# Last shared sum and last weight split behind the unit plan, unit 1 transposed early, two units scattered without pacing

## The chip, the core and the metric

The kernel runs on one core of a Trainium2 chip. The metric is the time of one launch in microseconds (us), the median over the runs. The engines are TensorE (PE), VectorE (DVE), ScalarE (ACT), GpSimd (POOL) and SyncE (SP), which here does nothing but issue DMAs and wait. Everything is float32. A product is made from three TensorE products of a high and a low part (`split3`): high by high, high by low, low by high.

## The reference

The input x has 16 batches of 512 tokens of 256 numbers. Each token is normalised, and three things are added up: x, a linear attention over the normalised rows, and a feed-forward block with a shared part and 16 routed experts, of which each token uses 4.

```python
xn = _layernorm(x)
# attention: Q, K = elu(.)+1;  context = (Q @ (K^T V)) / Z;  @ Wo.T + bo
combine = _route(xn, gate_weight)              # [tokens, 16], four entries per token, sum 2.5
up = einsum('th,ehi->eti', xn, expert_up)      # 16 experts, 256 -> 128
down = einsum('eti,eih->eth', silu(up), expert_down)
moe_out = einsum('te,eth->th', combine, down)
shared = silu(xn @ shared_up) @ shared_down    # 256 -> 512 -> 256
return x + attention(xn) + moe_out + shared
```

## The kernel before

There are two phases.

**The batch phase** runs over the 16 batches (`c`). For each batch the kernel normalises, transposes, computes keys, queries and the attention rows, the shared block in four slices, and the routing. POOL then scatters each normalised row with its weights four times, into the regions of the four experts that it goes to, in a table in HBM (`rows_by_expert`). One of the four copies (`scatter_first`, L497) also carries the second half of the row, the running sum of the token, which starts as x plus attention plus shared part. `shared_sum(c)` (L1012) adds the shared part to that half; it signals `y_summed`. In each batch one expert's weights are loaded and split as well: SP issues four DMAs (`load_set`, L365 to L367), DVE subtracts the last row (`set_shape`, L824), ACT writes the high part (`set_high`, L611), DVE the low part (`set_low`, L830). There is one landing buffer, `w_raw`, so `load_set(i)` waits until `set_low(i-1)` has been done.

**The unit phase** works on 143 units of 256 rows of one expert each. Which expert and which rows a unit has depends on the routing, so DVE first computes a plan (`count_units`, `plan_units`, `plan_rows`: some fifty small instructions, one behind the other). The plan ends in `u_tab` (L1134). PE turns it with four products into a bank (L1434, L1436; `plan_turned`), DVE copies it to SBUF as integers and packs the expert numbers into 24 words (L1225 to L1231; `plan_ready`). SP, PE, ACT and DVE wait for `plan_ready`; the last three then load the 24 words into registers (`load_experts`), and SP loads row numbers and waiting values word by word (L323).

A unit then goes through these steps:

- SP loads its rows (`load_rows`, L425) up to seven units ahead, and its running sums (`load_sums`, L435) up to four ahead. For unit 7 or so it waits until the last batch's scatters have landed (L424). `load_sums` waits until the scatters of earlier units that touch the same tokens have landed (L434); at `u >= 8` also for the buffer.
- PE transposes the rows (`turn_rows`, L1445) into a bank, ACT copies the high part (`rows_high`, L698), DVE the low part (`rows_low`, L1244).
- ACT copies the up weights of the unit's expert into a fixed buffer (`stage`, L708). For unit 0 this waits for all weights: `set_lo` at 20.
- PE makes the up product (`fu_done`), ACT silu and its high part (L718, L723), DVE the low part (L1267), PE the down product (`fd_done`), DVE adds it to the sums (`sum_up`, L1256; `y_ready`), and POOL scatters the new sums back (L574).

All order is written out by hand: each engine has its own list of instructions, and semaphores join them. POOL's two scatters of a unit are paced: the first waits for the down product of the next unit, the second for the up product of the unit three further on.

Of the kernel before, what the change touches and what calls it, by code (L numbers as in the profile page):

```python
# [21 lines left out]
def attention_and_routed_ffn(  # L22
# [17 lines left out]
    B, S, D = x.shape  # L40
    E, _, I = expert_up.shape
    T = B * S
    KD = D // P
    SUB = S // P
    GE = E // N_GROUP
    SH = shared_up.shape[1] // I
# [8 lines left out]
    UNITS = TOP_K * T // UR + E - 1  # L55
# [24 lines left out]
    with ExitStack() as ctx:  # L80
# [377 lines left out]
        def _(pool):  # L458
# [106 lines left out]
            for u in range(UNITS):  # L565
                pool.wait_ge(y_ready, u + 1)
                pool.wait_ge(id_ready, u + 1)
                pool.wait_ge(added[u % CLS], adds_until(u - CLS) if u >= CLS else PRIMED)
                for tile in range(2):
                    if tile == 0:  # L570
                        pool.wait_ge(fd_done, min(u + 2, UNITS))
                    else:
                        pool.wait_ge(fu_done, min(u + 4, UNITS))
                    G.indirect_dma_start(  # L574
                        out=half_rows[:, :], in_=f_y[u % YB][:, tile], in_offset=None,
                        out_offset=bass.IndirectOffsetOnAxis(ap=f_id[:, u % YB, tile:tile + 1], axis=0)
                    ).then_inc(added[u % CLS], 16)

        @block.scalar
        def _(act):  # L580
# [131 lines left out]
            for u in range(2):  # L712
                stage(u)
                rows_high(u)
            for u in range(UNITS):
# [12 lines left out]
        def _(dve):  # L728
# [408 lines left out]
            for c in range(B):  # L1137
# [35 lines left out]
                if not after:  # L1173
# [18 lines left out]
                    attention_rows(c)  # L1192
                    set_low(c + SH - 1)
                    plan_units()
                    dve.wait_ge(attn_ready, SUB * B)
                    shared_sum(c)
                    break
# [24 lines left out]
            plan_rows()  # L1222
            set_shape(SH + E - 1)
            dve.wait_ge(plan_turned, 1)
# [5 lines left out]
            planned()  # L1230
            V.tensor_copy(packed, packed_f).then_inc(plan_ready, 1)  # L1231
            set_low(SH + E - 1)

# [39 lines left out]
        def _(pe):  # L1273
# [176 lines left out]
            experts = load_experts(mybir.EngineType.PE)  # L1450
            turn_rows(0)
            for u in range(UNITS + 1):
                if u < UNITS:
# [6 lines left out]
                             f_l[u % 4][:, h].rearrange("p s t -> p (s t)")) for h in range(KD)]).then_inc(fu_done, 1)  # L1460
                if u == 0:
                    turn_rows(1)
                if u + 2 < UNITS:
# [42 lines left out]
```

## Time and profile before

| | us |
|---|---|
| median of 3 runs | 861.25 (861.08 to 861.83) |
| the profiled execution, its own time | 863.48 |
| its span, first to last instruction | 861.5 |
| PE busy in the span | 743.8 (86%) |
| DVE busy | 697.8 (81%) |
| POOL busy | 575.7 (67%) |
| DMA moved | 202.16 MB, mean 235 GB/s |

The batch phase takes the first 445 us, the plan lies between 446 and 460 us, the unit phase takes the rest. The page's second part has the span in 40 slices of 21.5 us: PE is busy nine tenths or more until slice 20, and the DMA engines are at six tenths or less until then; from slice 23 on the DMA engines are at nine tenths or more, and PE at seven or eight. So the bound is another in each phase. The time of the profiled execution is a little more than its span, since some of a launch lies before the first and behind the last instruction.

### The profile page before, as it was taken

Reading aid. Unit: us, or ns where it says so; the run is one execution under the profiler, and the core shown is the slowest. Engines: PE = TensorE matmul, PEld = TensorE weight load, DVE = VectorE, ACT = ScalarE, POOL = GpSimd, SP = SyncE. Lnnn points to the kernel's source line nnn. Section 1 sums busy time; section 2 is a strip of 40 time slices with the busy share of each in tenths; the row PEclk is TensorE's granted clock in tenths of the full one; section 3 lists DMA queues with packets and bytes.
Section 4 is the critical chain, followed back from the end, with each engine's and each line's share of the span. In section 5 each row is a group of like instructions: output and inputs, shape, how many; then the busy total and the mean of one; then the engine's idle time right before and its main releaser. Section 6 shows DMA issues by size and latency. Waiting matters only on the chain.

```text
span 861.5 us, 19903 instructions
## 1 busy us (share of the span) xinstructions
PE 743.8 (86%) x5264; PEld 678.1 (79%) x5264; DVE 697.8 (81%) x2390; ACT 565.6 (66%) x1142; POOL 575.7 (67%) x581
## 2 busy tenths in 40 slices
PE   4999999999999999999864987878888887888940
PEld 4899999999999999999863877777777776777830
DVE  5989999999999999999974887778777877787850
ACT  4876677776678676677512776767766776776730
POOL 1046667766677766776655677777777777777770
PEclk9999999999999999999985999999999999999985
DMA  6145544555545534433326999999999999999999
GB/s 175 68 145 209 197 147 173 198 185 206 183 151 183 192 135 150 153 116 127 114 99 237 285 327 336 328 321 329 342 311 333 337 333 317 336 331 332 328 313 304
DMA packets 142317, 202.16 MB, mean 235 GB/s; under 512 B 16176, under 2 KB 117184, under 8 KB 142208
## 3 DMA queue, kind: packets, MB, share of 16 engines
q1 hardware_dynamic: 114144, 116.47, 43.5%
q0 software_dynamic: 28064, 84.43, 25.5%
q8 instruction: 45, 0.74, 0.4%
q14 instruction: 64, 0.52, 0.2%
HBM read 104.19 MB, written 105.04 MB: 243 GB/s over the span
## 4 chain that ended last, share of the span: by engine, by line
PE 52%; DMA 22%; DVE 9%; issue 6%; POOL 3%; SPq 2%; ACT 1%; DVEq 1%; POOLq 0%; ACTq 0%
PE bank_a L316 24%; PE bank_y L316 11%; PE bank_x L316 11%; DMA rows_by_expert<-xn,f_id 10%; DMA x_in<-rows_by_expert 6%; DMA xn<-rows_by_expert 5%; POOL rows_by_expert L574 3%; DVE xn L1256 2%; PE bank_a L1445 2%; PE bank_a L1289 2%; DVE hs_l L1267 1%; SPq L435 1%; PE bank_x L1348 1%; SPq L323 1%; ACT xt_h L698 1%
## 5 line engine op out<-in xcount | busy, mean ns | idle before, releaser
L574 POOL DMA_INDIRECT rows_by_expert<-xn,f_id x286 | 278.0, 972 | 96.1 <-issue 55.2
L491 POOL DMA_INDIRECT rows_by_expert<-xn,slots_now x192 | 193.2, 1006 | 112.8 <-issue 45.2
L698 ACT CAST xt_h<-bank_a 128x512 fp32r<-128x512 f32 x143 | 83.9, 586 | 70.7 <-PE bank_a L1445 64.2
L1244 DVE TENSOR_TENSOR xt_l<-bank_a,xt_h 128x512 fp32r<-128x512 f32 x143 | 98.1, 686 | 25.6 <-ACT xt_h L698 24.7
L316 PE MATMUL bank_y<-ws,hs_h 128*128 128x256 f32 x512 | 95.7, 284 | 1.4 <-DVE hs_l L996 1.4
L497 POOL DMA_INDIRECT rows_by_expert<-xn,slots_now x64 | 79.8, 1247 | 22.8 <-issue 13.6
L316 PE MATMUL bank_x<-xt_h,ws 128*128 128x512 f32 x256 | 93.3, 406 | 1.0 <-DVE beyond L955 1.0
L316 PEld LDWEIGHTS bank_y<-ws,hs_h 128*128 128x128 f32 x512 | 82.2, 191 | 4.5 <-DVE hs_l L996 1.6
L718 ACT ACTIVATE hid<-bank_x 128x256 f32<-128x256 f32 x143 | 54.8, 383 | 40.4 <-PE bank_x L316 37.4
L316 PE MATMUL bank_y<-ws,hs_l 128*128 128x256 f32 x256 | 73.1, 285 | 0.0
L1445 PE MATMUL bank_a<-ident,xn 128*128 128x128 f32 x288 | 47.8, 291 | 23.4 <-DMA xn<-rows_by_expert 22.6
L316 PE MATMUL bank_a<-we,hs_h 128*128 x288 | 63.0, 311 | 5.3 <-DVE hs_l L1267 1.9
L651 ACT ACTIVATE k_f<-bank_a,minus_one 128x256 f32<-128x256 f32 x64 | 30.4, 474 | 55.7 <-PE bank_a L316 53.9
L316 PE MATMUL bank_y<-we,hs_h 128*128 x284 | 61.2, 308 | 6.4 <-issue 3.9
L316 PE MATMUL bank_x<-xt_h,k_h 128*128 128x256 f32 x288 | 64.9, 287 | 1.9 <-DVE xt_l L1244 1.9
L1445 PE MATMUL bank_a<-ident,x_in 128*128 128x128 f32 x284 | 44.8, 280 | 23.5 <-DMA x_in<-rows_by_expert 23.3
L1256 DVE SCALAR_TENSOR_TENSOR xn<-bank_a,w,xn 128x256 f32<-128x256 f32 x144 | 62.5, 475 | 0.4 <-PE bank_a L316 0.3
L316 PE MATMUL bank_x<-xt_h,k_l_p 128*128 128x256 f32 x284 | 62.2, 282 | 0.0
L1256 DVE SCALAR_TENSOR_TENSOR xn<-bank_y,w,xn 128x256 f32<-128x256 f32 x142 | 61.6, 474 | 0.0
L1267 DVE TENSOR_TENSOR hs_l<-hid,hs_h 128x256 fp32r<-128x256 f32 x143 | 59.6, 417 | 0.7 <-ACT hs_h L723 0.7
L316 PEld LDWEIGHTS bank_a<-we,hs_h 128*128 128x128 f32 x288 | 45.6, 192 | 16.7 <-issue 15.7
L723 ACT CAST hs_h<-hid 128x256 fp32r<-128x256 f32 x143 | 58.5, 409 | 0.1
(279 smaller groups left out, 2387.6 us busy)
## 6 DMA issues: line engine op xcount, KB each, us to landing
xn<-rows_by_expert SPq DMA_DIRECT2D x215, 272.0 KB
x_in<-rows_by_expert SPq DMA_DIRECT2D x71, 272.0 KB
rows_by_expert<-spare SPq DMA_DIRECT2D x22, 544.0 KB, 5.4
x_in<-in_L_attn_x_dram SPq DMA_DIRECT2D x16, 512.0 KB, 3.9
out_dram<-rows_by_expert SPq DMA_DIRECT2D x8, 1024.0 KB, 13.9
rows_by_expert<-xn,f_id POOLq DMA_INDIRECT x286
rows_by_expert<-xn,slots_now POOLq DMA_INDIRECT x256
w_raw<-in_L_ffn_expert_up_dram SPq DMA_DIRECT2D x32, 64.0 KB
```

Of the source, the lines that this page charges most:

```text
L316: last = nc.tensor.matmul(dst, a, b, start=start and k == 0, stop=stop and k == n - 1, skip_group_check=mixed)
L491: G.indirect_dma_start(out=half_rows[:, :], in_=xn[:, c % NB, s, 0:RW], in_offset=None, out_offset=bass.IndirectOffsetOnAxis(ap=slots_now[ ...
L497: G.indirect_dma_start(out=by_expert[:, :], in_=xn[:, c % NB, s, :], in_offset=None, out_offset=bass.IndirectOffsetOnAxis(ap=slots_now[:, ...
L574: G.indirect_dma_start(out=half_rows[:, :], in_=f_y[u % YB][:, tile], in_offset=None, out_offset=bass.IndirectOffsetOnAxis(ap=f_id[:, u % ...
L651: S_.activation(k_f[:, s, :], A[s][:, 0:D], ACT.Exp, bias=minus_one[:, 0:1])
L698: S_.copy(f_h[u % 4], A[u % 2][:, :].rearrange("p (c s t) -> p c s t", c=KD, s=2)).then_inc(fx_hi, 1)
L718: S_.activation(f_hid[u % 2], X[u % 2][:, 0:UR], ACT.Silu).then_inc(fs_done, 1)
L723: S_.copy(f_hh[u % 2], f_hid[u % 2]).then_inc(fh_hi, 1)
L1244: V.tensor_tensor(f_l[u % 4], A[u % 2][:, :].rearrange("p (c s t) -> p c s t", c=KD, s=2), f_h[u % 4].bitcast(F32), ALU.subtract).then_inc ...
L1256: last = V.scalar_tensor_tensor(out=y, in0=f_dn[u % 2][tile][:, 0:D], scalar=w2[:, u % 4, tile:tile + 1], in1=y, op0=ALU.mult, op1=ALU.add)
L1267: V.tensor_tensor(f_hl[u % 2], f_hid[u % 2], f_hh[u % 2].bitcast(F32), ALU.subtract).then_inc(fh_lo, 1)
L1445: last = T_.transpose(A[u % 2][:, (2 * h + tile) * P:(2 * h + tile + 1) * P], f_rows[u % RB][:, tile, h * P:(h + 1) * P], ident[:, :])
```

## The change

Four places differ. On DVE, the last batch's `set_low` (the split of the last but one weight, index `SH + E - 2`) and `shared_sum` go from the middle of the plan to behind it, between `plan_rows` and the wait for the turned plan; the last weight's `set_shape` goes from there to behind `plan_ready`. On PE, unit 1 is transposed ahead of the first up product. On ACT, the weights of units 0 and 1 are staged ahead of the high parts of their rows. On POOL, the scatters of units 0 and 1 are no longer paced.

```diff
@@ gpsimd: the scatters of the unit phase
                 for tile in range(2):
-                    if tile == 0:
-                        pool.wait_ge(fd_done, min(u + 2, UNITS))
-                    else:
-                        pool.wait_ge(fu_done, min(u + 4, UNITS))
+                    if u >= 2:
+                        if tile == 0:
+                            pool.wait_ge(fd_done, min(u + 2, UNITS))
+                        else:
+                            pool.wait_ge(fu_done, min(u + 4, UNITS))
@@ scalar
             for u in range(2):
                 stage(u)
+            for u in range(2):
                 rows_high(u)
@@ vector: the last batch, and the plan
                     attention_rows(c)
-                    set_low(c + SH - 1)
                     plan_units()
-                    dve.wait_ge(attn_ready, SUB * B)
-                    shared_sum(c)
                     break
...
             plan_rows()
-            set_shape(SH + E - 1)
+            dve.wait_ge(attn_ready, SUB * B)
+            shared_sum(B - 1)
+            set_low(SH + E - 2)
             dve.wait_ge(plan_turned, 1)
...
             V.tensor_copy(packed, packed_f).then_inc(plan_ready, 1)
+            set_shape(SH + E - 1)
             set_low(SH + E - 1)
@@ tensor
             turn_rows(0)
+            turn_rows(1)
             for u in range(UNITS + 1):
...
-                if u == 0:
-                    turn_rows(1)
```

On VectorE, at the end of the plan, the rows read so before (`we` is the expert weights, `w_raw` the raw one, `u_tab` the plan's table, `q_f` the place of its integer copy):

```order
L1134 TENSOR_SCALAR u_tab<-u_class_n 128x4x2
L824 TENSOR_TENSOR w_raw<-w_raw,up_last 128x256
L1225 CAST q_f<-bank_a 7x256
L1226 TENSOR_TENSOR q_f<-bank_a,place 1x144
L1229 TENSOR_REDUCE q_f<-q_f 1x24
L1231 CAST q_f<-q_f 1x24
L830 TENSOR_TENSOR we<-w_raw,we 128x512
```

and so now (every line number is two or one higher):

```order
L1136 TENSOR_SCALAR u_tab<-u_class_n 128x4x2
L1014 TENSOR_TENSOR xn<-bank_y,xn 128x4x256
L832 TENSOR_TENSOR we<-w_raw,we 128x512
L1226 CAST q_f<-bank_a 7x256
L1227 TENSOR_TENSOR q_f<-bank_a,place 1x144
L1230 TENSOR_REDUCE q_f<-q_f 1x24
L1232 CAST q_f<-q_f 1x24
L826 TENSOR_TENSOR w_raw<-w_raw,up_last 128x256
L832 TENSOR_TENSOR we<-w_raw,we 128x512
```

The shared sum and the first of the two weight splits now stand between the table and its integer copy, where the last weight's subtraction stood; that one stands behind the four instructions that make the plan ready.

On TensorE, at the start of the unit phase, before:

```order
L1445 MATMUL bank_a<-ident,xn 128x128 x4
L316 MATMUL bank_x<-xt_h,k_h 128x256
L316 MATMUL bank_x<-xt_l,k_h 128x256
L316 MATMUL bank_x<-xt_h,k_h 128x256 x2
L316 MATMUL bank_x<-xt_l,k_h 128x256
L316 MATMUL bank_x<-xt_h,k_h 128x256
L1445 MATMUL bank_a<-ident,xn 128x128 x8
L316 MATMUL bank_x<-xt_h,k_h 128x256
```

and now:

```order
L1447 MATMUL bank_a<-ident,xn 128x128 x8
L316 MATMUL bank_x<-xt_h,k_h 128x256
L316 MATMUL bank_x<-xt_l,k_h 128x256
L316 MATMUL bank_x<-xt_h,k_h 128x256 x2
L316 MATMUL bank_x<-xt_l,k_h 128x256
L316 MATMUL bank_x<-xt_h,k_h 128x256
L1447 MATMUL bank_a<-ident,xn 128x128 x4
L316 MATMUL bank_x<-xt_h,k_h 128x256
```

Unit 1's four transposes went from between the two up products to ahead of the first; between them only unit 2's are left.

## Rows read from the trace of the kernel before

**Rows 1.** DMA and clock by stretch: busy of the engines, PEclk, DMA share, GB/s.

```profile
474.00:475.00 1.00, 1.00 (x9) 1.00 (x9) 1.00 (x4) 0.15 (x2) 0.00 (x0) 0.81 1.10 370
475.00:480.00 5.00, 4.66 (x37) 4.20 (x36) 3.91 (x13) 4.38 (x11) 2.54 (x3) 1.00 0.89 250
...
485.00:490.00 5.00, 4.54 (x37) 4.08 (x36) 4.19 (x14) 4.06 (x9) 3.78 (x5) 1.00 0.67 198
...
515.00:850.00 335.00, 266.83 (x1975) 236.00 (x1973) 247.19 (x744) 220.08 (x491) 248.73 (x257) 0.97 0.99 329
```

**Rows 2.** Timeline of DVE through the plan: start, duration, instruction, idle before it.

```profile
445.44 0.68 DVE L830 TENSOR_TENSOR we<-w_raw,we 128x512 fp32r<-128x512 f32 x1
446.04 0.42 DVE L1053 TENSOR_TENSOR k_f<-x_in,n_units 128x256 f32<-128x256 f32 x1
...
450.14 1.22 DVE L1012 TENSOR_TENSOR xn<-bank_y,xn 128x1024 f32<-128x1024 f32 x1
451.28 0.16 DVE L1087 TENSOR_SCALAR u_tab<-u_ended 128x2 f32<-128x2 f32 x1
...
456.24 0.42 DVE L824 TENSOR_TENSOR w_raw<-w_raw,up_last 128x256 f32<-128x256 f32 x1
...
458.30 0.41 DVE L1225 CAST q_f<-bank_a 7x256 uint32<-7x256 f32 x1 [1.64 <-PE bank_a L1436]
...
459.29 0.17 DVE L1231 CAST q_f<-q_f 1x24 uint32<-1x24 f32 x1
```

**Rows 3.** Timeline of PE at the plan and at the first units.

```profile
456.39 0.59 PE L1434 MATMUL bank_a<-ident,u_tab 128*7 128x128 f32 x2 [10.45 <-DVE u_tab L1134]
...
463.71 1.12 PE L1445 MATMUL bank_a<-ident,xn 128*128 128x128 f32 x4 [5.44 <-DMA xn<-rows_by_expert]
466.23 0.58 PE L316 MATMUL bank_x<-xt_h,k_h 128*128 128x256 f32 x1 [1.40 <-DVE xt_l L1244]
...
467.67 1.91 PE L1445 MATMUL bank_a<-ident,xn 128*128 128x128 f32 x8
470.13 0.58 PE L316 MATMUL bank_x<-xt_h,k_h 128*128 128x256 f32 x1 [0.55 <-DVE xt_l L1244]
...
479.67 0.51 PE L316 MATMUL bank_y<-we,hs_h 128*128 x2 [0.19 <-issue]
```

**Rows 4.** Timeline of SP's issues, 446 to 488 us.

```profile
446.15 0.80 SPq L365 DMA_DIRECT2D w_raw<-in_L_ffn_expert_up_dram  x2
...
447.47 0.43 SPq L367 DMA_DIRECT2D up_last<-in_L_ffn_expert_up_dram  x1
...
460.59 2.29 SPq L425 DMA_DIRECT2D xn<-rows_by_expert  x4
...
480.34 0.42 SPq L425 DMA_DIRECT2D xn<-rows_by_expert  x1
487.03 0.37 SPq L435 DMA_DIRECT2D xn<-rows_by_expert  x1
```

**Rows 5.** DMA traffic, 444 to 454 us, in 40 slices of 0.25 us.

```profile
GB/s 0 0 0 122 383 52 0 0 0 0 0 0 76 158 55 317 424 126 348 115 133 157 100 89 148 250 296 174 18 0 174 366 18 0 0 139 383 35 0 0
```

**Rows 6.** Timeline of ACT, 455 to 480 us.

```profile
456.69 0.62 ACT L611 CAST we<-w_raw 128x512 fp32r<-128x512 f32 x1 [15.16 <-DVE w_raw L824]
461.65 0.62 ACT L708 CAST k_h<-we 128x512 fp32r x1 [4.34 <-issue]
464.86 0.58 ACT L698 CAST xt_h<-bank_a 128x512 fp32r<-128x512 f32 x1 [2.59 <-PE bank_a L1445]
```

**Rows 7.** Timeline of POOL at the first units, and of DVE's first addition.

```profile
466.63 0.96 POOL L497 DMA_INDIRECT rows_by_expert<-xn,slots_now  x1 [0.30 <-issue]
476.85 0.98 POOL L574 DMA_INDIRECT rows_by_expert<-xn,f_id  x1 [9.26 <-PE bank_y L316]
...
481.92 0.96 POOL L574 DMA_INDIRECT rows_by_expert<-xn,f_id  x1 [0.30 <-DVE f_id L1250]
...
474.29 0.87 DVE L1256 SCALAR_TENSOR_TENSOR xn<-bank_a,w,xn 128x256 f32<-128x256 f32 x2
```

## The prediction

> **What bounds the kernel now.** I read three views in this order. First the busy shares by stretch: from 515 to 850 us the 16 DMA engines are busy 0.99 of the time and PE 267 of 335 us [rows 1]. So the unit phase is bound by the DMA engines, and a faster engine there gives nothing. What can be won is time in which the DMA engines have too little to do near its start: 0.33 of the stretch 485 to 490 us (1.65 us) and 0.11 of 475 to 480 us (0.55 us) [rows 1].
>
> Second, SP's issues, to see why the DMA engines starve: between 480.34 and 487.03 us SP issues nothing, because the next load of running sums (unit 8, the first that needs the results of earlier units) waits until the scatters of units 0 to 2 have landed [rows 4].
>
> Third, POOL and PE, to see what makes those scatters late: POOL issues the first one at 476.85 us after waiting 9.26 us, although DVE finished unit 0's sums at 474.29 + 0.87 = 475.16 us; then it goes back to back, four scatters in 481.92 - 476.85 = 5.07 us, 1.27 us each [rows 7]. So in this stretch POOL is the slow link, and what counts is when its chain starts.
>
> **The plan's path (DVE).** Before, the split of the last but one weight costs the plan 446.04 - 445.44 = 0.60 us and the shared sum 451.28 - 450.14 = 1.14 us [rows 2]. Both go, so PE turns the table 1.74 us earlier, at 456.39 - 1.74 = 454.65 us [rows 3]. PE's turning and its hand-over last 458.30 - 456.39 = 1.91 us, and in it DVE now has 1.14 + 0.60 = 1.74 us of work [rows 2, 3]: hidden, with 0.2 us to spare. The integer copy starts at about 456.6 and the plan is ready at 459.46 - 1.74 = 457.7 us. The shared sum's own readers, POOL's last four scatters, start the last one at 466.63 us, one after another behind earlier scatters [rows 7], so the later sum costs them nothing.
>
> **SP.** The load of the last weight waits for the split that was moved. SP issued its four DMAs from 446.15 to 447.90 us, right behind that split [rows 4]; now the split ends at about 456.45, and they are issued from there to 458.2 us, past the moment at which the plan is ready. So SP starts on the unit phase 0.5 us after `plan_ready`, not with it. From `plan_ready` to the first row load took 460.59 - 459.46 = 1.13 us, and the load landed 463.71 - 460.59 = 3.12 us later [rows 3, 4]. Now: 458.2 + 1.13 + 3.12 = 462.45 us, 1.26 us earlier than before.
>
> **The last weight is what is late next.** Its landing is not in a row by itself. The traffic that began behind 446.15 us is over by 451.0 us at the latest, and the last 0.75 us of it looks like one of POOL's scatters, whose pulses stand at 451.6 and 452.9 us too [rows 5]: a landing 4.05 to 4.85 us after the first issue, now 460.5 to 461.3 us. I take 460.5, since the scatters return every 1.27 us. Then DVE's subtraction (0.45 us to ACT's start) and ACT's 0.62 us follow [rows 2, 6], so ACT is free at 461.6 us. Only then does ACT load the expert words, which took 461.65 - 459.46 = 2.19 us [rows 2, 6]: 463.8 us. Two staging copies of 0.5 to 0.62 us put unit 0's high part at 464.8 to 465.0 us, against 464.86 us before [rows 6]. With the later landing it is 465.8 us. So unit 0's up product stays at 466.2 us (range 466.1 to 467.2); what the plan won is eaten by the last weight.
>
> **Unit 1 ahead of the first product.** Before, the second up product started 470.13 - 466.23 = 3.90 us behind the first: unit 1's transposes came in between, and then ACT's and DVE's parts, with PE idle for 0.55 us at the end [rows 3]. Now unit 1's parts are made while the first product runs, and the second follows after that product (467.67 - 466.23 = 1.44 us) and four transposes (1.12 us) [rows 3]: 2.56 us. It starts at 468.8 us, 1.34 us earlier. From there to DVE's first addition it was 474.29 - 470.13 = 4.16 us [rows 3, 7]; kept, unit 0's sums are ready at 473.8 us.
>
> **Unpaced scatters.** POOL can issue 0.3 us behind the sums: before at 475.45 us, in place of 476.85 us [rows 7]. That is 1.4 us more, so its first scatter is at 474.1 us, 2.75 us earlier. Unit 2 is still paced: its first scatter needs the fourth down product, which began at 479.67 us and takes about 1 us [rows 3]; moved by 1.34 us that is 479.3 us, and with POOL's 0.3 us it is 479.6 us, against 481.92 us: **2.3 us earlier**. SP's release goes from 487.03 to about 484.7 us.
>
> **The sum.** Read from POOL's chain it is 2.3 us. Read from the DMA engines it is the idle time that is filled, 1.65 + 0.55 = 2.2 us. I take 2.2 us of the profiled execution's 863.48 us: 861.3 us. The median of the runs shown is 2.23 us below that execution's time, so for the median 861.25 - 2.2 = **859.0 us**. The parts that are costed at nothing: the shared sum and split (cover: PE's turning; uncovered 1.74 us), the last weight's subtraction and split behind the plan (cover: the row load, 0.1 us short), the extra DMA traffic of a third of a megabyte at 456 to 461 us instead of 446 to 451 us (cover: idle DMA engines).
>
> **Rivals.**
>
> *The DMA engines take most of it back: 860.4 us.* From 474 to 475 us they are already at 1.10 [rows 1], and scatters that come 2.3 us earlier go among the loads that are in flight, so both land later. Also SP must wait for the last batch's scatters, which end with POOL's instruction at 466.63 us [rows 7], and that does not move; so its earlier start may be gone by then. If only half of the hole at 485 to 490 us closes, 0.8 us is won. For it speaks the share above 1; against it the 0.89 of the next five microseconds. The Trainium skill ("DMA: Bandwidth & Descriptors", Issuing engines are not separate DMA queues) says that DMAs issued from SP and from POOL all run on the same 16 engines and interleave; the trace agrees so far, as shares of over 1 stand only where both issue. By that rule the sum could not pass the idle time.
>
> *TensorE's clock rises earlier: 857.6 us.* At the start of the unit phase the granted clock is 0.50, PE has idle gaps of 1.40 and 0.55 us between its first groups [rows 3], and the clock rises to 1.00 (2.4 GHz) only within 474 to 475 us (0.81) [rows 1]. The second unit came 3.90 us behind the first at the low clock, while POOL needs 2 x 1.27 = 2.53 us for a unit [rows 3, 7]. With the gaps gone the rise may come one unit earlier, which brings the chain forward by up to 1.4 us more, if the DMA engines find room for it: 2.2 + 1.4 = 3.6 us won. The Trainium skill ("TensorE: Matmul & The Clock Gate", What's actually happening) says that the throttled state is the default and that activity releases it. The trace agrees in that the clock rose after PE's work became unbroken. The opposite also counts: if the clock still rises at 474.4 us, TensorE's work up to there is a fixed amount, and part of the 1.34 us is lost; that belongs to the first rival's time.
>
> *The last weight is late: slower, 863 us.* Its 0.32 MB now share the DMA engines with POOL's scatters and with the first row loads (from 459.3 us). Unit 0's product stands 5.7 us behind the landing. The point from which it decides is 2.3 us of delay, a landing at 462.8 us; with three row loads of 272 KB ahead of its last bytes at 360 GB/s it would be 2.3 us late, and only with a wait of some 4 us (landing 464.5) does the kernel lose 1.8 us. Against it: landings took 4.05 to 4.85 us, and here 6.3 or more are needed [rows 5].
>
> **How the numbers follow.** Forecast (858.2 to 860.0): 0.45. Earlier clock: 0.15. Most taken back, or nothing changed: 0.30. Late weight or another loss: 0.10. A measurement of this kernel can tell about 0.2%, 1.7 us, from no change. Faster by more than that, below 859.5 us: most of the forecast (0.38), the early clock, and a twentieth from the next: 0.58. Within 0.2%: 0.32. Slower: 0.10. The range 857.2 to 861.5 us reaches from the early clock to no gain at all.
>
> **What would show it.** In the profile after: the table turned at 454.6 us and the integer copy at 456.6 without a wait for DVE; SP's weight DMAs from 456.4 to 458.2 and the first row load at 459.3; ACT's first staging copy near 463.8, with the wait in front of it on the last weight; the up products at 466.2 and 468.8 us; POOL's first unit scatter at 474.1 and its fifth at 479.6; SP's pause ending at 484.7 and a share near 1 in 485 to 490 us. It would be wrong if the pause ends earlier but the DMA share falls elsewhere, or if the first up product is later than 467.2 us.

## The result, and the profile after

The changed kernel is faster: 860.39 us median of 17 runs (857.99 to 863.19) against 862.66 us of the kernel before on the same chips (17 runs, 860.71 to 865.35). The ratio is 0.9972, 95% interval 0.9961 to 0.9984, which is 1.4 to 3.4 us, 2.4 us in the middle. The forecast was 2.2 us. The three runs shown ahead of the prediction had a median of 861.25 us; over 17 runs it is 1.4 us higher, so the gain is read from the ratio and not from 861.25. All ratios are of fast runs, so the one slow run on record, 2603.46 us of the masked kernel before, is in none of them.

The profiled execution of the changed kernel has a span of 857.6 us against 861.5 us. Of these 3.9 us, about 1.0 us was there before the edits begin: the last of the attention rows starts at 443.67 us, where before it started at 444.65 us, and up to there both programs are the same. So all places below are counted from that start ("from the last attention rows"); by that count the span ends at 413.9 us, before at 416.9 us.

VectorE through the plan (start, duration, instruction, idle before it), changed kernel:

```profile
443.67 0.88 DVE L1030 SCALAR_TENSOR_TENSOR xn<-bank_a,rz,x_in 128x256 f32<-128x256 f32 x2
...
453.52 1.21 DVE L1014 TENSOR_TENSOR xn<-bank_y,xn 128x1024 f32<-128x1024 f32 x1
454.65 0.74 DVE L832 TENSOR_TENSOR we<-w_raw,we 128x512 fp32r<-128x512 f32 x1
455.58 0.41 DVE L1226 CAST q_f<-bank_a 7x256 uint32<-7x256 f32 x1 [0.18 <-PE bank_a L1438]
...
459.73 0.46 DVE L826 TENSOR_TENSOR w_raw<-w_raw,up_last 128x256 f32<-128x256 f32 x1 [2.86 <-DMA up_last<-in_L_ffn_expert_up_dram]
```

Beside [rows 2]: from the start of the subtraction to the integer copy it was 2.06 us before, 0.42 us of them the subtraction and 1.64 us wait. It is 2.06 us again, and now the shared sum and the split stand in them and 0.18 us of wait is left. The last row is the subtraction of the last weight, whose landing is now waited for.

SP's issues and its waits, changed kernel:

```profile
455.42 0.80 SPq L365 DMA_DIRECT2D w_raw<-in_L_ffn_expert_up_dram  x2
...
458.71 2.29 SPq L425 DMA_DIRECT2D xn<-rows_by_expert  x4
...
468.18 0.81 SPq L435 DMA_DIRECT2D xn<-rows_by_expert  x1
473.55 0.37 SPq L425 DMA_DIRECT2D x_in<-rows_by_expert  x1
476.66 0.38 SPq L435 DMA_DIRECT2D xn<-rows_by_expert  x1
...
484.20 0.37 SPq L435 DMA_DIRECT2D xn<-rows_by_expert  x1
...
SPq L424 <- DMA rows_by_expert<-xn,slots_now: 4.3, 1, 4.3
```

The last row (who waited for whom: us in total, times, longest) is from the stretch 465 to 486 us, and is SP's only wait for another engine's work or a DMA in it. So SP stands for 4.3 us at the rows of unit 7, until the last batch's scatters have landed (473.55 us). Before, it stood there for 0.6 us, and for 2.3 and 2.2 us ahead of unit 8's sums:

```profile
SPq L323 <- DMA rows_by_expert<-xn,f_id: 2.3, 1, 2.3
SPq L434 <- DMA rows_by_expert<-xn,f_id: 2.2, 1, 2.2
SPq L424 <- DMA rows_by_expert<-xn,slots_now: 0.6, 1, 0.6
```

In the changed kernel unit 8's sums are issued at 484.20 us with no wait for unit scatters any more. From the last attention rows that is 40.5 us, before it was 42.4 us [rows 4].

TensorE and POOL, changed kernel:

```profile
462.00 2.24 PE L1447 MATMUL bank_a<-ident,xn 128*128 128x128 f32 x8 [6.46 <-DMA xn<-rows_by_expert]
464.98 0.58 PE L316 MATMUL bank_x<-xt_h,k_h 128*128 128x256 f32 x1 [0.74 <-DVE xt_l L1246]
...
467.14 0.56 PE L316 MATMUL bank_x<-xt_h,k_h 128*128 128x256 f32 x1
...
472.43 0.96 POOL L575 DMA_INDIRECT rows_by_expert<-xn,f_id  x1 [4.97 <-DVE xn L1258]
...
478.51 0.96 POOL L575 DMA_INDIRECT rows_by_expert<-xn,f_id  x1 [1.19 <-PE bank_y L316]
```

The second up product starts 2.16 us behind the first, where it was 3.90 us [rows 3]. POOL waits 4.97 us in place of 9.26 us [rows 7], and then for unit 0's sums and not for a pace.

The stretches (PE, PEld, DVE, ACT, POOL busy, then PEclk, DMA share, GB/s), changed kernel:

```profile
469.00:470.00 1.00, 1.00 (x5) 0.65 (x5) 0.24 (x2) 0.57 (x2) 0.00 (x0) 0.51 1.08 261
470.00:471.00 1.00, 1.00 (x10) 1.00 (x10) 0.72 (x2) 1.00 (x3) 0.00 (x0) 1.00 0.92 320
...
475.00:480.00 5.00, 4.72 (x38) 4.26 (x37) 4.17 (x14) 3.50 (x9) 3.10 (x4) 1.00 0.73 229
...
485.00:490.00 5.00, 4.67 (x37) 4.21 (x37) 4.05 (x13) 4.01 (x11) 3.78 (x5) 1.00 1.06 378
...
515.00:850.00 335.00, 267.39 (x1957) 238.29 (x1956) 246.19 (x739) 218.54 (x487) 246.94 (x254) 0.95 0.99 329
```

Beside [rows 1]: the hole of the DMA engines at 485 to 490 us is closed (1.06), but 475 to 480 us has become emptier (0.73 for 0.89), behind the place where SP stood at unit 7. The long stretch behind is as it was, 0.99. Since the two spans are shifted by 1 us, here is the DMA share once more, counted from the last attention rows:

| us from the last attention rows | 10-15 | 15-20 | 20-25 | 25-30 | 30-35 | 35-40 | 40-45 | 45-50 |
|---|---|---|---|---|---|---|---|---|
| before | 0.30 | 0.65 | 1.05 | 1.01 | 0.87 | 1.03 | 0.70 | 0.96 |
| changed | 0.56 | 0.82 | 1.01 | 1.00 | 0.66 | 1.01 | 1.05 | 1.04 |

From 30 to 45 us the idle time went from 2.0 to 1.4 us only. From 10 to 20 us it went from 5.3 to 3.1 us; about 1 us of that is the last weight's 0.32 MB, which is loaded there now (an estimate, at the 329 GB/s of the long stretch).

### The profile page after: what moved, and what is told of

Its sections match the earlier page's. It is cut to its first block, busy times and chain, and to the rows that moved or that the text cites. A ratio compares the mean times of both kernels' runs of the same rounds, so it can differ in the third digit from the quotient of the medians.

```text
span 857.6 us, 19901 instructions
## 1 busy us (share of the span) xinstructions
PE 745.2 (87%) x5264; PEld 679.9 (79%) x5264; DVE 698.6 (81%) x2390; ACT 566.1 (66%) x1142; POOL 576.9 (67%) x581
## 3 DMA queue, kind: packets, MB, share of 16 engines
q0 software_dynamic: 28064, 84.43, 25.7%
## 4 chain that ended last, share of the span: by engine, by line
PE 57%; DMA 20%; DVE 8%; issue 5%; SPq 3%; POOL 3%; ACT 1%; DVEq 0%; POOLq 0%; ACTq 0%
PE bank_a L316 25%; PE bank_x L316 13%; PE bank_y L316 12%; DMA x_in<-rows_by_expert 7%; DMA rows_by_expert<-xn,f_id 7%; DMA xn<-rows_by_expert 5%; PE bank_a L1447 3%; POOL rows_by_expert L575 2%; PE bank_a L1291 2%; DVE xn L1258 1%; SPq L323 1%; SPq L435 1%; DVE hs_l L1269 1%; DMA rows_by_expert<-xn,slots_now 1%; PE bank_x L1350 1%
## 5 line engine op out<-in xcount | busy, mean ns | idle before, releaser
L1246 DVE TENSOR_TENSOR xt_l<-bank_a,xt_h 128x512 fp32r<-128x512 f32 x143 | 98.1, 686 | 21.7 <-ACT xt_h L699 20.8
L1447 PE MATMUL bank_a<-ident,xn 128*128 128x128 f32 x288 | 48.0, 292 | 24.4 <-DMA xn<-rows_by_expert 24.1
L316 PE MATMUL bank_y<-we,hs_h 128*128 x284 | 63.4, 316 | 6.7 <-issue 4.0
L1447 PEld LDWEIGHTS bank_a<-ident,xn 128*128 128x128 f32 x288 | 32.8, 146 | 33.3 <-DMA xn<-rows_by_expert 32.3
```

Of the source, the lines that this page charges most:

```text
L316: last = nc.tensor.matmul(dst, a, b, start=start and k == 0, stop=stop and k == n - 1, skip_group_check=mixed)
L1246: V.tensor_tensor(f_l[u % 4], A[u % 2][:, :].rearrange("p (c s t) -> p c s t", c=KD, s=2), f_h[u % 4].bitcast(F32), ALU.subtract).then_inc ...
L1447: last = T_.transpose(A[u % 2][:, (2 * h + tile) * P:(2 * h + tile + 1) * P], f_rows[u % RB][:, tile, h * P:(h + 1) * P], ident[:, :])
```

## The experiments

Each run is compared with the kernel before on its own chip. Repeated profiles of the same kernel agree within 1.3 us in the places at the start of the unit phase. They agree less well in the end of the span: three profiles of the changed kernel end at 413.2, 413.9 and 415.5 us from the last attention rows. So places are read from the profiles, and gains from the ratios, whose intervals are about 0.2% to either side. The places in one table, in us from the start of the last attention rows:

| kernel | plan ready | up 0 | up 1 | unit scatter 1st | 5th | rows of unit 7 | sums of unit 8 | ratio (95%) |
|---|---|---|---|---|---|---|---|---|
| before | 14.8 | 21.6 | 25.5 | 32.2 | 37.3 | 27.6 | 42.4 | |
| before, masked | 14.8 | 21.8 | 25.7 | 32.3 | 37.5 | 28.9 | 42.9 | 0.9999 (0.9979 to 1.0019) |
| changed | 13.2 | 21.3 | 23.5 | 28.8 | 34.8 | 29.9 | 40.5 | 0.9972 (0.9961 to 0.9984) |
| changed, masked | 13.2 | 21.0 | 23.1 | 28.4 | 34.4 | 28.8 | 40.1 | 0.9959 (0.9943 to 0.9976) |
| the same again | 13.1 | 20.9 | 23.1 | 27.8 | 34.4 | 29.4 | 40.8 | 0.9974 (0.9955 to 0.9994) |
| VectorE's edits alone | 13.1 | 20.9 | 24.8 | 30.1 | 35.3 | 28.6 | 40.3 | 1.0014 (0.9998 to 1.0030) |
| PE's and ACT's alone | 14.8 | 21.7 | 23.8 | 30.1 | 35.3 | 28.8 | 40.0 | 0.9990 (0.9974 to 1.0006) |
| POOL's alone | 14.8 | 21.7 | 25.6 | 30.9 | 37.3 | 28.8 | 42.2 | 0.9992 (0.9972 to 1.0012) |
| all but POOL's | 13.2 | 21.5 | 23.6 | 30.0 | 35.2 | 28.2 | 40.8 | 0.9992 (0.9980 to 1.0004) |
| the same again | 13.2 | 21.2 | 23.3 | 29.3 | 34.6 | 28.5 | 40.0 | 0.9976 (0.9957 to 0.9995) |
| weight steps back | 13.8 | 21.1 | 23.3 | 28.3 | 35.2 | 28.8 | 40.5 | 0.9983 (0.9964 to 1.0001) |
| 48 products of constants | 12.7 | 21.1 | 23.3 | 28.6 | 34.6 | 29.1 | 41.7 | 0.9956 (0.9936 to 0.9977) |
| words early | 13.1 | 22.1 | 24.2 | 29.5 | 35.5 | 29.6 | 39.7 | 0.9975 (0.9958 to 0.9993) |
| words early, 59 products | 12.8 | 21.2 | 22.5 | 27.1 | 33.8 | 29.7 | 39.9 | 0.9960 (0.9944 to 0.9976) |

**The control.** All further kernels carry one small edit, a mask on each value that SP waits against, which changes no value:

```diff
-            return fours[engine, i][-4 + u % 4]
+            return fours[engine, i][-4 + u % 4] & 0x1fff if i >= 2 else fours[engine, i][-4 + u % 4]
```

> The kernel before, with one addition that all the following runs carry: each value that SP waits against is masked to 13 bits first (it is below 4,600, so nothing changes in it), which adds one register instruction per wait, about five a unit. It is the control for the rest. SP issues a unit's two loads with 0.62 to 0.96 us between them and has 2.69 us for a unit, so both theories expect a ratio to before of 0.999 to 1.001. If it is above 1.002, SP's wait-to-issue time counts even in the stretch where the DMA engines are full.

Measured 862.0 us, ratio 0.9999. The mask delays the issue of unit 3's sums by 1.8 us (28.2 for 26.4) and unit 8's by 0.5 us, and no time shows for it, within 0.2%. In this kernel SP's own time for a unit's loads early in the phase is therefore not seen to count; unit 8's sums wait for unit scatters here too. But the mask brings SP later to unit 7 in all the kernels that follow, which matters for how their places are read.

> The changed kernel with the same mask. Both theories: 0.9972 as measured without it (0.996 to 0.9985). In the trace the same picture as in the changed kernel: POOL's first unit scatter near 472.4 to 473.5 us, TensorE's clock rising near 470 us, SP held for some 4 us by the last batch's scatters.

Measured 859.14 us, ratio 0.9959; the gain is there with the mask too. SP is held for only 1.5 us in all here, not 4, since with the mask it comes later to the wait; it is released at 28.8 us in place of 29.9. The other places came as expected: POOL's first unit scatter at 473.0 us in the trace, the clock rising at 470.7 us.

**Each engine's edits alone.** VectorE's:

```diff
-                    set_low(c + SH - 1)
                     plan_units()
-                    dve.wait_ge(attn_ready, SUB * B)
-                    shared_sum(c)
...
             plan_rows()
-            set_shape(SH + E - 1)
+            dve.wait_ge(attn_ready, SUB * B)
+            shared_sum(B - 1)
+            set_low(SH + E - 2)
...
+            set_shape(SH + E - 1)
             set_low(SH + E - 1)
```

> The kernel before (masked) with VectorE's edits alone: shared sum and last but one weight split behind the plan, last weight's subtraction behind plan_ready. Counted from the last attention rows, the plan is ready 1.75 us earlier (13.05 in place of 14.80 us). Theory A (the last weight eats what the plan won, so unit 0 gains at most 0.3 us, and unit 1 and the clock gain nothing): first up product at 21.3 to 21.8 us against 21.8, clock rise still near 29.6, end of the span 0 to 0.7 us earlier, ratio 0.999 to 1.0005. Theory B (the plan's path carries over): end 1.2 to 1.7 us earlier, ratio 0.9985 or less.

Measured 861.60 us, ratio 1.0014 (0.9998 to 1.0030): no gain, though the plan is ready 1.7 us earlier. Up 0 came 0.9 us earlier than in the control, more than expected. The expectation on the clock missed. It rose at 23.9 us and not near 29.6 us, although TensorE's gap ahead of up 0 was still there:

```profile
462.75 0.58 PE L316 MATMUL bank_x<-xt_h,k_h 128*128 128x256 f32 x1 [1.40 <-DVE xt_l L1244]
...
466.65 0.39 PE L316 MATMUL bank_x<-xt_h,k_h 128*128 128x256 f32 x1 [0.62 <-DVE xt_l L1244]
...
465.00:466.00 1.00, 1.00 (x6) 0.70 (x4) 0.10 (x1) 0.71 (x2) 0.56 (x1) 0.58 0.91 331
466.00:467.00 1.00, 0.38 (x4) 0.35 (x4) 0.98 (x3) 1.00 (x4) 0.00 (x0) 1.00 1.05 384
```

(Timeline of TensorE and stretches as above; the idle time ahead of a product stands in brackets; the granted clock is the third number from the end.) With both gaps of the kernel before, the clock was high 3 us behind the first up product, where before it took 8 us.

TensorE's and ScalarE's:

```diff
 turn_rows(0)
+turn_rows(1)
...
-                if u == 0:
-                    turn_rows(1)
...
             for u in range(2):
                 stage(u)
+            for u in range(2):
                 rows_high(u)
```

> The kernel before with TensorE's and ScalarE's edits alone: unit 1 transposed ahead of the first up product, and units 0 and 1 staged ahead of their high parts. Theory A (the two gaps of TensorE go, so the clock rises some 3 us earlier, and the unit chain comes forward): second up product about 2.2 to 2.6 us behind the first in place of 3.90, clock at 1.0 by 472 us in place of 474.4, POOL's fifth unit scatter 1.5 to 2.5 us earlier than 481.9, ratio 0.9975 to 0.999. Theory B (the gain comes from the plan's path): the same second product, but ratio 0.999 to 1.001, because SP and the DMA engines start no earlier.

Measured 860.92 us, ratio 0.9990 (0.9974 to 1.0006). The places came as theory A says: up 1 is 2.1 us behind up 0, the clock high by 26 us (470.2 us in the trace), the fifth scatter 2.2 us earlier. The ratio lies in both theories' ranges and does not tell them apart. But on the same chip the changed kernel with the mask was 1.8 us faster (859.14 us; 95% interval of the difference of the medians, from resampling the runs, 0.5 to 3.6 us), so this part alone is not the whole gain.

POOL's:

```diff
                 for tile in range(2):
-                    if tile == 0:
-                        pool.wait_ge(fd_done, min(u + 2, UNITS))
-                    else:
-                        pool.wait_ge(fu_done, min(u + 4, UNITS))
+                    if u >= 2:
+                        if tile == 0:
+                            pool.wait_ge(fd_done, min(u + 2, UNITS))
+                        else:
+                            pool.wait_ge(fu_done, min(u + 4, UNITS))
```

> The kernel before with the scatters of units 0 and 1 unpaced, nothing else. Theory A (POOL's chain is the slow link at the start of the unit phase, and the gain is the time by which it starts earlier): the first unit scatter moves from 476.85 to about 475.5 us, but unit 2's stays within 0.3 us of 481.9, since its pace is set by the down products, which do not move; the gain is small, ratio 0.9990 to 1.0005. Theory B (the pacing itself is most of the gain): ratio 0.9985 or less.

Measured 860.93 us, ratio 0.9992 (0.9972 to 1.0012), and in the trace just what theory A says: the first scatter is 1.4 us earlier, the fifth and the sums of unit 8 hardly move. Timeline of POOL:

```profile
472.24 0.96 POOL L575 DMA_INDIRECT rows_by_expert<-xn,f_id  x1 [7.93 <-DVE xn L1257]
...
475.34 0.96 POOL L575 DMA_INDIRECT rows_by_expert<-xn,f_id  x1 [0.88 <-DVE xn L1257]
...
478.66 0.96 POOL L575 DMA_INDIRECT rows_by_expert<-xn,f_id  x1 [1.10 <-PE bank_y L316]
```

Ahead of the third and the fifth scatter POOL waits, for unit 1's sums and for unit 2's pace, so what the first wins is lost again at 478.66 us. The ratio's interval holds both theories; what speaks for theory A is the trace.

**All but POOL's**, twice, the second time beside the changed kernel on one chip:

> The changed kernel (masked) with units 0 and 1 paced again, so VectorE's and TensorE's and ScalarE's edits without POOL's. Theory A (POOL's fifth unit scatter is set by the pace of unit 2 and the product chain): first scatter 1.5 us later than with all edits (about 30 us after the last attention rows), fifth within 0.5 us of 34.5, end within 0.5 us of the changed kernel's 413.2, ratio to before 0.996 to 0.998. Theory B (unpacing matters once the rest is early): fifth scatter and end 1 us or more later, ratio 0.998 or more.

Measured 859.55 us, ratio 0.9992 (0.9980 to 1.0004). The places are near theory A's (first scatter at 30.0 us, fifth at 35.2 us where 34.0 to 35.0 was expected, end at 413.3 us), but the ratio missed its range and lies in theory B's. On the same chip, though, VectorE's edits alone had 861.60 us, and the one difference between the two kernels is TensorE's and ScalarE's edits: they are worth 2.0 us here (0.6 to 3.0 us, by resampling as above).

> The changed kernel (masked) once more, on the same chip as the three that follow, since two chips gave its relatives ratios that lie up to 0.3% apart. Both theories: 0.996 to 0.998, and a profile like the one before: end 413 to 414 us after the last attention rows.

> The changed kernel (masked) with units 0 and 1 paced again, once more, now beside it on one chip. Theory A (unpacing is worth little): its median is within 0.6 us of the changed kernel's. Theory B (unpacing brings half of the gain, as the first run's 0.9992 against 0.9959 on another chip says): its median is 1.2 to 2.8 us above the changed kernel's, ratio 0.998 to 1.000.

Measured 860.07 us (0.9974) for the changed kernel and 860.59 us (0.9976) for the paced one: 0.5 us apart, within theory A's bound. The fifth scatter is 0.2 us apart there (34.4, 34.6). The first pair of ratios (0.9959, 0.9992) came from two chips, which may be the reason of their distance. With 12 runs of each, the 0.5 us can be anything from 2.7 us in favour of the unpaced scatters to 2.2 us against them, so their worth is not shown. The profiled end of the repeated changed kernel, 415.5 us, missed its expectation of 413 to 414.

**The weight steps back in their place**, which takes the last weight out of the start of the unit phase:

```diff
                     attention_rows(c)
+                    set_low(c + SH - 1)
                     plan_units()
...
-            set_low(SH + E - 2)
+            set_shape(SH + E - 1)
...
-            set_shape(SH + E - 1)
             set_low(SH + E - 1)
```

> The changed kernel (masked) with the two weight steps put back where they were before: the split of the last but one weight inside the plan and the last weight's subtraction between plan and table copy; the shared sum stays behind the plan. It costs the plan 0.60 us again, but SP has no weight to load at plan_ready and ScalarE no high part to make. Theory A (the last weight is what is late in the changed kernel): first up product at 20.3 to 20.8 us after the last attention rows against 21.0 with the weight late, the wait for the word load gone from between, the first row load 0.3 to 0.6 us earlier. By the chain the end is 0.2 to 0.7 us earlier, too little to show in a ratio (0.995 to 0.9975). Theory B (the weight is covered): first up product 0.5 us later than in the changed kernel, end the same or later.

Measured 859.64 us, ratio 0.9983 (0.9964 to 1.0001). The places speak against theory A: up 0 is at 21.1 us, no earlier than the masked changed kernel's 21.0 and 20.9. ScalarE has both weights staged early and then waits for TensorE's transposes, timeline of ScalarE:

```profile
458.67 1.14 ACT L709 CAST k_h<-we 128x512 fp32r x2 [3.19 <-issue]
462.50 0.59 ACT L699 CAST xt_h<-bank_a 128x512 fp32r<-128x512 f32 x1 [2.70 <-PE bank_a L1447]
```

What up 0 waits for is the landing of unit 0's rows, 18.3 to 18.6 us in the changed kernel with and without the late weight. The last weight is covered, but thinly. Here ScalarE's high part comes 1.15 us behind the transposes' start, and so it does in both masked profiles of the changed kernel. It is 1.62 us in the unmasked one, 1.50 and 1.40 us with all but POOL's edit, and 2.34 us in the kernel with early words below. So the late weight holds unit 0 up by 0 to 0.5 us, and once by 1.2 us.

**TensorE kept busy**, to ask what the low clock costs:

```diff
+            def idle_products(n):
+                for i in range(n):
+                    T_.matmul(X[1][:, :], ones_wide[:, :], ws[:, 0, 0, :], start=True, stop=True)
+
+            idle_products(30)
             pe.wait_ge(plan_made, 1)
...
+            idle_products(4)
             pe.wait_ge(plan_ready, 1)
+            idle_products(8)
             experts = load_experts(mybir.EngineType.PE)
+            idle_products(6)
```

> The changed kernel (masked), in which TensorE makes 48 products of constants with shared weights into a bank that is free, while it would wait for the plan and for the first rows: 30 ahead of turning the plan, 4 behind that, 14 around its load of expert words. Their results are overwritten by unit 1's up product. Theory A (the low clock at the start is part of what bounds the first units): granted clock 1.00 from the first up product on, up products 2.0 to 2.4 us apart from the start, POOL's fifth unit scatter 1 us or more earlier than 34.5, end another 0.5 to 1.5 us earlier, ratio 0.994 to 0.996. Theory B (from here on SP's wait for the last batch's scatters and the DMA engines set the start): the products come earlier, but the loads of sums for units 4 and 8 do not, and the end stays at 413.2 within 0.5 us.

Measured 857.32 us, ratio 0.9956 (0.9936 to 0.9977). But the clock was not high at the first products: it fell again at 20.5 us, behind a gap of 2.04 us ahead of the transposes, and rose at 27.3 us. The places are those of the changed kernel, up to unit 8's sums, which come at 41.7 us. So this run does not say what the low clock costs. Yet its time is 2.2 us below that of all but POOL's and 2.3 us below that of the weight steps back, on the same chip (intervals 0.3 to 3.9 us), and no place in the table says where that comes from.

**SP's words earlier**, and then, with more products of constants, both:

```diff
-            if u % 4 == 0:
+            if u % 4 == 0 and (engine, i, u) not in fours:
+                fours[engine, i, u] = True
...
+                if u >= ROWS_AHEAD and (u - (ROWS_AHEAD - SUMS_AHEAD)) % 4 == 0 and u - (ROWS_AHEAD - SUMS_AHEAD) < UNITS:
+                    for k in range(CLS):
+                        four_from(mybir.EngineType.SP, 2 + k, u - (ROWS_AHEAD - SUMS_AHEAD), PRIMED, PRIMED + 32 * UNITS)
                 if u < UNITS:
                     load_rows(u)
```

> The changed kernel (masked), in which SP loads the four table words that the waits of units 4, 8, 12, ... need one step earlier, ahead of that step's row load, and so ahead of the wait for the last batch's scatters in unit 7's case. The same number of loads in another place. Theory A (SP's wait for the last batch's scatters and the word loads behind it leave the DMA engines short between 28 and 33 us after the last attention rows): unit 4's sums are issued 1.2 to 2 us earlier (29.5 to 30.5 in place of 31.4 to 33), the share of that stretch rises, end 0.5 to 1.5 us earlier, ratio 0.3 to 1.5 thousandths below the changed kernel's. Theory B (the DMA engines are full, what is issued earlier only queues): same issue times, but end within 0.4 us.

Measured 861.01 us, ratio 0.9975, no better than the changed kernel beside it (860.07 us, 0.9974). Unit 4's sums do go 1.2 us earlier (30.7 for 31.9), unit 8's 1.1 us earlier (39.7 for 40.8), which theory B did not expect. The end does not follow (415.2 for 415.5 us), as theory B has it. The test is not clean, since in this profile unit 0's up product came 1.1 us later, behind the last weight.

> The kernel of the run before with TensorE's products of constants as well, 59 of them: 30 and 4 around turning the plan, 22 around the load of expert words, and 3 between the first transposes and the first up product, where the kernel with 48 of them lost the clock again. Theory A (the low clock bounds the first units): clock 1.00 from before the first up product on, second product 2.3 us or less behind the first, third at 25 us or earlier against 26.5, POOL's fifth unit scatter at 33.8 or earlier, end 0.5 us or more below the run before. Theory B (rows, SP and the DMA engines set the pace from here): the products come earlier, the loads of sums for unit 8 and the end do not.

Its further edit is TensorE's of the run with 48 products, with `idle_products(14)` in place of `idle_products(6)` and `idle_products(3)` behind `turn_rows(1)`. Measured 859.60 us, ratio 0.9960 (0.9944 to 0.9976). Here the granted clock is 1.00 throughout, timeline and stretches:

```profile
456.00:462.00 6.00, 5.45 (x27) 4.09 (x26) 1.29 (x3) 2.21 (x5) 4.47 (x6) 1.00 0.80 252
462.00:466.00 4.00, 3.15 (x23) 2.38 (x21) 2.61 (x7) 2.53 (x8) 2.86 (x3) 1.00 0.91 306
...
462.81 0.39 PE L316 MATMUL bank_x<-xt_h,k_h 128*128 128x256 f32 x1 [0.34 <-DVE xt_l L1250]
...
464.10 0.36 PE L316 MATMUL bank_x<-xt_h,k_h 128*128 128x256 f32 x1
...
468.74 0.96 POOL L579 DMA_INDIRECT rows_by_expert<-xn,f_id  x1 [3.27 <-DVE xn L1262]
```

The products are 1.29 us apart, the first unit scatter is at 27.1 us, the fifth at 33.8 us, all earlier than in any other kernel, and unit 8's sums stay at 39.9 us. The low clock therefore costs the products something and unit 8's sums nothing. What it costs in time is open: the run is 1.4 us below the same kernel without the products (861.01 us), with an interval from 2.9 us less to 0.2 us more. The kernels with products of constants have the lowest median on their chip both times (857.32 against 859.55 to 861.60; 859.60 against 860.07 to 861.01). But their ratios' intervals overlap the changed kernel's, so neither is shown to be the better version.

**What follows.** Unit 8's sums are issued at 42.2 to 42.9 us in the kernel before and with POOL's edit alone, and at 39.7 to 40.8 us in every other kernel but the one with 48 products (41.7), whether the fifth scatter is at 33.8 or at 35.5 us. So there is something like a floor near 40 us, which VectorE's edits alone reach, and TensorE's alone too. The traces point at SP's own chain: the rows of unit 7 at 28.2 to 29.9 us, and from there the issues and word loads to unit 8, 10.1 to 12.6 us. In the changed kernel's three traces SP waits for no unit scatter between the two.

That this chain is the bound is argued and not tested. For it speaks that ahead of unit 8's sums SP waits for unit scatters only in the kernel before (4.5 us), the same masked, POOL's alone (1.7 us) and the first profile of all but POOL's (1.2 us). But the last batch's scatters hold SP at unit 7 for 4.3 us only without the mask. With it that wait is 0.9 to 1.8 us in the changed kernel and most of its relatives, 0.3 us with the words early, and none at all with PE's and ACT's alone, POOL's alone and all but POOL's. There SP simply comes to unit 7 at 28.2 to 28.8 us, since the mask has slowed it. So the floor of the masked kernels is in part the mask's.

What is not settled is how the time follows from the places. VectorE's edits alone reach the floor and their ratio is 1.0014, with an interval that ends at 1.0030 on one side and 0.9998 on the other; TensorE's alone reach it too and have 0.9990; all together have 0.9972 (0.9959 and 0.9974 masked). The three parts' ratios add up to 0.4 thousandths of gain, and all together give 2.6 to 4.1, but each of the three is known to 1.6 or 2 thousandths only, so these sums do not show that the parts need each other. The comparisons on one chip say more. TensorE's and ScalarE's edits bring 2.0 us (0.6 to 3.0) where VectorE's are in place, and VectorE's and POOL's together bring 1.8 us (0.5 to 3.6) where TensorE's and ScalarE's are. So the runs speak for a gain from more than one edit; how it divides between VectorE's and POOL's stays open.

## Why the prediction was right or wrong, step by step

- **The size.** 2.2 us forecast, 2.4 us measured (1.4 to 3.4). Right in number, and partly by luck: neither of the two sums that gave 2.2 us came out as it was made, as the last three points show.
- **The plan's path.** Right to 0.2 us: the table is turned 10.0 us from the last attention rows, 1.74 us earlier, and the integer copy follows at 11.9 us, 1.74 us earlier, with a wait of 0.18 us where 0.2 us were left over. The plan is ready 1.6 us earlier, as the packing's last copy took 0.31 us where it had taken 0.17 us.
- **SP and the first row load.** Expected 1.26 us earlier; it was issued 0.9 us earlier and landed 0.7 us earlier (18.33 for 19.06). The term of 1.13 us from `plan_ready` to the first row load was too small behind the weight's issues: 458.71 us is 1.52 us behind their end at 457.19 us.
- **The last weight is what is late next.** The landing was sized right, 4.3 us behind the first issue at 455.42 us. The step's conclusion, that the weight eats what the plan won, mostly fell: with the weight out of the way up 0 was no earlier than in the masked changed kernel, and only in the unmasked profile did the weight hold it up, by 0.5 us. The term that was mis-sized is ScalarE's word load, put at 2.19 us; it took 1.74 us in the changed kernel, and 1.3 us with the mask. Up 0 was expected to stay where it was and came 0.3 us earlier (0.8 to 0.9 us with the mask).
- **Unit 1 ahead of the first product.** Right in kind. The second up product stands 2.16 us behind the first, expected 2.56 us. The transposes and products overlap in the trace (the second product starts 0.71 us behind the start of the 1.06 us of transposes), so the sum of their durations was too long.
- **The clock.** The forecast left it where it was and gave a chance of 0.15 to an earlier rise. It rose 26.3 us from the last attention rows, 3.4 us earlier than before. So that half of the rival came true. The rival's mechanism, that the rise follows from the closed gaps, is neither shown nor refuted. In the three profiles with the gaps open and the plan as it was the clock rose at 29.5 to 30.7 us, and with the gaps closed alone at 26.0 us. But with VectorE's edits alone, and the gaps open, it rose at 23.9 us. Its price of 1.4 us is open as well: with the clock high throughout unit 8's sums were no earlier, and the time was 1.4 us less, not clear of noise.
- **Unpaced scatters.** The first came 3.4 us earlier (2.75 expected) and the fifth 2.4 us (2.3 expected). That the fifth is what counts failed: SP was expected to be released by unit 2's scatter; in the changed kernel it is not waiting for it ahead of unit 8.
- **SP's release.** Expected 2.3 us earlier, measured 1.9 us, and for another reason: SP had stood 4.3 us at the wait for the last batch's scatters, and its own chain ran from there. The prediction named that wait in the rival "the DMA engines take most of it back" and not in the forecast. There SP's earlier start did go (rows of unit 7 at 29.9 us, before 27.6 us). The rival in turn had the moment wrong: the wait does not end with POOL's last instruction but with the landing, 7.1 us behind its start, and that instruction did move, from 22.0 to 22.8 us. Two of POOL's scatters on the way took 1.46 and 1.40 us in place of 0.96 us, each of them beside one of VectorE's instructions on two tensors, which stand elsewhere in time now. The second of the two, changed kernel:

```profile
460.87 0.69 DVE L832 TENSOR_TENSOR we<-w_raw,we 128x512 fp32r<-128x512 f32 x1 [0.69 <-ACT we L612]
461.00 1.40 POOL L491 DMA_INDIRECT rows_by_expert<-xn,slots_now  x1 [0.30 <-issue]
```

In the five kernels with VectorE's weight steps where they were, the last of these scatters starts at 22.0 to 22.1 us, in the nine with them moved at 22.3 to 22.9 us.

- **The DMA engines' idle time.** The sum put 1.65 + 0.55 = 2.2 us of idle time as filled. The hole at 485 to 490 us closed as forecast. At 475 to 480 us the idle time grew, from 0.55 to 1.35 us, and this is the prediction's own sign of being wrong: the pause ended earlier and the share fell elsewhere. Counted from the last attention rows, the stretch from 30 to 45 us, with both places in it, gave back 0.6 us. What the sum left out is the filling at 10 to 20 us, where SP's first loads start 0.9 us earlier.

On the chip's engines the prediction cites the Trainium skill ("DMA: Bandwidth & Descriptors", Issuing engines are not separate DMA queues): DMAs of SP and POOL run on the same 16 engines and interleave. The trace agrees in that the last batch's scatters, which POOL issued at 22.8 us, landed beside SP's loads only by 29.9 us. That is 7.1 us; before it was 5.6 us (22.0 to 27.6 us). But that SP's earlier loads held them up is not shown: in the masked kernel before, whose loads start no earlier, SP's load behind that wait came 6.9 us after the scatter.

## What to carry to other kernels

Work that only a later phase reads can stand where the engine waits for another engine's short answer: here 1.9 us of VectorE's work went into the 2.06 us from the plan's table to its integer copy, at a cost of 0.15 us to the plan. It was not quite free elsewhere, since POOL's scatters beside the moved work took longer. Before counting a gain in a pipeline's start, follow the issuing queue from there to the next wait, and list all the waits that it passes: behind the one removed (unit 2's scatters) stood one that no edit brought forward (the last batch's scatters and SP's own issues). Do not call a forecast's mechanism right because its number is. And where single profiles of one kernel end 2 us apart, use them for the order of events, and interleaved timings for the gain.

## What was not expected of the hardware

- TensorE's granted clock rose anywhere between 23.7 and 26.3 us from the last attention rows in three profiles of the changed kernel (one without and two with the mask), with up products at the same places within 0.4 us. In the two profiles of all but POOL's edit it rose at 26.1 and 24.1 us.
- With 48 products of constants, a gap of 2.04 us of TensorE was followed by 1.38 us of transposes and a gap of 0.98 us, and in that second gap the clock fell. With 59 products the gaps in the same stretch were 0.20, 0.35 and 0.34 us, and 0.79 us behind the second up product, and it stayed high.
- In the nine kernels with the weight steps moved, one or two of POOL's scatter instructions during the plan took 1.4 to 1.5 us in place of 0.96 us, each time beside one of VectorE's instructions of 0.7 us on two tensors.
- Three profiles of the same changed kernel agree within 0.5 us on the first up product and differ by 2.3 us in their end.
